# A four-layer graph network: wide layer fed from the normalised rows, linear branch's products inside the adjacency loop

## The diff under test

In layer 1 TensorE now transposes the rows as soon as ScalarE has normalised them, and VectorE applies the scale and shift per partition while it moves the turned bank from PSUM. The same scale and shift on the untransposed rows, which the residual sum needs, follow two banks behind. GpSimd's addition waits for these rows and no longer for the last transposes. TensorE waits for two marks on `o_all` before it writes the PSUM banks that the sums of attention were read from. In layer 2 the 25 products with `W_lin` leave the stretch ahead of the loop: one is made ahead of each window's products, all in PSUM bank 7, and VectorE adds biases and the own term one and two windows behind, between two builds of adjacency blocks.

```diff
--- before.py
+++ after.py
@@ -231,7 +231,7 @@
                 'L2_gnn_b_gcn', 'L2_gnn_b_lin', 'L3_gnn_b2']
         rows = sb("rows", [P, len(ROWS), D])
         COLS = ['L0_gnn_b1', 'L0_gnn_b2', 'L0_gnn_gamma', 'L0_gnn_beta', 'L3_gnn_b1',
-                'L3_gnn_gamma', 'L3_gnn_beta']
+                'L3_gnn_gamma', 'L3_gnn_beta', 'L1_gnn_g1', 'L1_gnn_b1']
         cols = sb("cols", [P, len(COLS) + HC])
         col = {n: cols[:, i:i + 1] for i, n in enumerate(COLS)}
         bf1 = [cols[:, len(COLS) + c:len(COLS) + c + 1] for c in range(HC)]
@@ -822,7 +822,7 @@
             for s in range(STEPS2):
                 pool.tensor_scalar(onehot2[:, s * P:(s + 1) * P], iota_node[:, :], rel[:, s:s + 1], None, ALU.is_equal).then_inc(sem("merge_onehot"), 1)
 
-            pool.wait_ge(sem("x1T_mm"), NB)
+            pool.wait_ge(sem("x1"), NB)
             pool.tensor_tensor(w3(bufA), w3(bufA), rows[:, 3:4, :].to_broadcast([P, NW, D]), ALU.add).then_inc(sem("x1_bf2"), 1)
             pool.wait_ge(sem("table_stored"), 14 * 16)
             gather(1, h3_rows, D, sem("e_added"))
@@ -1542,6 +1542,13 @@
             v.wait_ge(sem("deg_sqrt"), 1)
             step(v.reciprocal(dinv[:, :], dinv[:, :]))
 
+            def x1_turned(b):
+
+                c0, n_ = BANKS[b]
+                v.wait_ge(sem("x1T_mm"), b + 1)
+                v.tensor_scalar(bufB[:, c0:c0 + n_], ps[:, b % 2 * BANK:b % 2 * BANK + n_], col['L1_gnn_g1'], col['L1_gnn_b1'],
+                                ALU.mult, ALU.add).then_inc(sem("x1T_out"), 1)
+
             v.wait_ge(sem("biases_in"), UNROLL)
             for b, (c0, n_) in enumerate(BANKS):
                 w0, w1 = tiles_of(b)[0], tiles_of(b)[-1] + 1
@@ -1549,22 +1556,25 @@
                 step(v.tensor_tensor(w3(bufA)[:, w0:w1, :], h[:, w0:w1, :], w3(ps[:, c0:c0 + n_]), ALU.add))
                 if b in part_ends:
                     settle()
-                    ln_part(2, w3(bufA), part_ends.index(b))
-
-            def x1_turned(b):
-                c0, n_ = BANKS[b]
-                v.wait_ge(sem("x1T_mm"), b + 1)
-                v.tensor_copy(bufB[:, c0:c0 + n_], ps[:, b % 2 * BANK:b % 2 * BANK + n_]).then_inc(sem("x1T_out"), 1)
-            for b, (c0, n_) in enumerate(BANKS):
+                    v.sem_inc(sem("o_all"), 1)
+                    p = part_ends.index(b)
+                    ln_part(2, w3(bufA), p)
+                    if p == len(PARTS) - 1:
+                        for done in PARTS[0]:
+                            x1_turned(done)
+
+            def x1_rows(b):
                 w0, w1 = tiles_of(b)[0], tiles_of(b)[-1] + 1
-                v.wait_ge(sem("normed"), 2 * NW + w1)
                 a = w3(bufA)[:, w0:w1, :]
                 step(v.tensor_tensor(a, a, rows[:, 1:2, :].to_broadcast([P, w1 - w0, D]), ALU.mult))
                 settle()
                 v.tensor_tensor(a, a, rows[:, 2:3, :].to_broadcast([P, w1 - w0, D]), ALU.add).then_inc(sem("x1"), 1)
-                if b:
-                    x1_turned(b - 1)
-            x1_turned(NB - 1)
+            for b in range(NB):
+                if b not in PARTS[0]:
+                    x1_turned(b)
+                    x1_rows(b - len(PARTS[0]))
+            for b in range(NB - len(PARTS[0]), NB):
+                x1_rows(b)
 
             v.wait_ge(sem("x1_bf2"), 1)
             for b, (c0, n_) in enumerate(BANKS):
@@ -1599,16 +1609,17 @@
 
             step(v.tensor_tensor(rows[:, 6, :], rows[:, 6, :], rows[:, 7, :], ALU.add))
             settle()
-            for w in range(NW):
-                c0 = product_bank(NW + w)
+            v.wait_ge(sem("g2_out"), NW)
+
+            def add_linear(w):
+
                 v.wait_ge(sem("lin_mm"), w + 1)
-                v.tensor_tensor(w3(bufB)[:, w, :], ps[:, c0:c0 + D], rows[:, 6, :], ALU.add).then_inc(sem("lin_out"), 1)
-
-            v.wait_ge(sem("lin_out"), NW)
-            v.wait_ge(sem("g2_out"), NW)
-            for w in range(NW):
+                v.tensor_tensor(w3(bufB)[:, w, :], ps[:, B7:B7 + D], rows[:, 6, :], ALU.add).then_inc(sem("lin_out"), 1)
+
+            def add_own(w):
+
+                v.wait_ge(sem("lin_out"), w + 1)
                 step(v.scalar_tensor_tensor(w3(bufB)[:, w, :], w3(bufA)[:, w, :], dinv[:, w:w + 1], w3(bufB)[:, w, :], ALU.mult, ALU.add))
-            settle()
 
             def convolved(b):
                 c0, n_ = BANKS[b]
@@ -1627,9 +1638,17 @@
                     v.wait_ge(sem("s2_mm"), w - 1)
                 for part in range(2):
                     adjacency(v, NW + w, sem("a2_made"), part)
+                add_linear(w - 1)
+                if w >= 2:
+                    add_own(w - 2)
                 b, past = divmod(w - 2, 4)
                 if b >= 0 and past == 3:
+                    settle()
                     convolved(b)
+            add_linear(NW - 1)
+            add_own(NW - 2)
+            add_own(NW - 1)
+            settle()
             for b in range((NW - 2) // 4, NB):
                 convolved(b)
 
@@ -2240,8 +2259,10 @@
                     i = b * HC + c
                     if i >= 5:
                         pe.wait_ge(sem("ffn1_out"), i - 4)
+                    elif i in (0, 2):
+                        pe.wait_ge(sem("o_all"), NB + (2 if i == 0 else 3))
                     pe.matmul(ps[:, product_bank(i):product_bank(i) + n], Wt[:, W_F1 + c, :], bufB[:, c0:c0 + n], start=True, stop=True).then_inc(sem("ffn1_mm"), 1)
-            turn_and_multiply(w3(bufA), lambda b: pe.wait_ge(sem("x1"), b + 1), sem("x1T_mm"), sem("x1T_out"), 0, widen)
+            turn_and_multiply(w3(bufA), all_normed(2 * NW), sem("x1T_mm"), sem("x1T_out"), 0, widen)
             pe.wait_ge(sem("ffn1_out"), NB * HC)
             for b in range(NB):
                 for w in tiles_of(b):
@@ -2251,21 +2272,18 @@
                 i.then_inc(sem("ffn_mm"), 1)
 
 
-            def convolve(i_):
-
-                w = i_ % NW
-                if 5 <= i_ < NW + 5:
-                    pe.wait_ge(sem("g2_out"), i_ - 4)
-                elif i_ >= NW + 5:
-                    pe.wait_ge(sem("lin_out"), i_ - NW - 4)
-                pe.matmul(ps[:, product_bank(i_):product_bank(i_) + D], hT[:, w * P:(w + 1) * P], Wt[:, W_GCN if i_ < NW else W_LIN, :],
-                          start=True, stop=True).then_inc(sem("gcn_mm") if i_ < NW else sem("lin_mm"), 1)
+            def convolve(w):
+
+                if w >= 5:
+                    pe.wait_ge(sem("g2_out"), w - 4)
+                pe.matmul(ps[:, product_bank(w):product_bank(w) + D], hT[:, w * P:(w + 1) * P], Wt[:, W_GCN, :],
+                          start=True, stop=True).then_inc(sem("gcn_mm"), 1)
             turn_and_multiply(h, all_normed(4 * NW), sem("hT_mm"), sem("hT_out"), NB, each_window(convolve))
-            for i_ in range(NW, 2 * NW):
-                convolve(i_)
             pe.wait_ge(sem("g2_out"), NW)
-            pe.wait_ge(sem("lin_out"), NW)
             for w in range(NW):
+                if w:
+                    pe.wait_ge(sem("lin_out"), w)
+                pe.matmul(ps[:, B7:B7 + D], hT[:, w * P:(w + 1) * P], Wt[:, W_LIN, :], start=True, stop=True).then_inc(sem("lin_mm"), 1)
                 pe.wait_ge(sem("a2_made"), w + 1)
                 for b in range(NW):
                     i = pe.matmul(ps[:, w * P:(w + 1) * P], adj[w % 2][:, b * P:(b + 1) * P], w3(bufA)[:, b, :], start=b == 0, stop=b == NW - 1)
```

## What the kernel has to compute

```python
def L1(x, ...):                       # attention layer, then the wide part
    ...
    x1 = _layernorm(x + attn, g1, b1)               # normalise, * g1 + b1
    ffn = gelu(x1 @ Wf1 + bf1) @ Wf2 + bf2          # 128 -> 512 -> 128
    return _layernorm(x1 + ffn, g2, b2)

def L2(x, edge_index, W_gcn, b_gcn, W_lin, b_lin):
    h = x @ W_gcn
    dinv = rsqrt(max(deg, 1))
    conv = segment_sum(h[src] * (dinv[src] * dinv[dst])[:, None], dst) + b_gcn   # with self-loops
    lin = x @ W_lin + b_lin
    return relu(conv + lin)

h = relu(layernorm(x)); x = x + L1(h, ...)
h = relu(layernorm(x)); x = x + L2(h, ...)
```

## Baseline

| | us |
|---|---|
| median of 3 runs | 1938.96 (1934.46 to 1946.04) |
| the profiled execution | 1946.16 |
| span of the profile | 1944.6 |
| TensorE matmul busy | 1674.9 (86%) |
| VectorE busy | 1381.6 (71%) |
| ScalarE busy | 586.5 (30%) |
| GpSimd busy | 840.1 (43%) |
| matmuls of the adjacency loop, L2271 | 142.1 (1250 matmuls) |
| layer 1 from its residual sum to the last wide product | 1150.6 to 1193.1 |
| adjacency loop, first product to last | 1259.8 to 1408.3 |

### Profiler output for the unedited kernel

One profiled execution on the slowest core, in us unless ns is written; L12 is line 12 of the kernel. 1 busy time (PEld: TensorE's weight loads), 2 busy tenths in 40 slices (PEclk: granted clock), 3 DMA queues, 4 the chain that ended last, 5 costly groups with the idle time before them and its releaser, 6 DMA issues.

```text
span 1944.6 us, 42306 instructions
## 1 busy us (share of the span) xinstructions
PE 1674.9 (86%) x12235; PEld 1535.1 (79%) x12236; DVE 1381.6 (71%) x3104; ACT 586.5 (30%) x1339; POOL 840.1 (43%) x888
## 2 busy tenths in 40 slices
PE   4756999996699999999999849599979988888886
PEld 2444888885599899998998837499978888888885
DVE  5896888857668758586587473977677766777774
ACT  1355333335135435354354125300011111111112
POOL 1000000001777777777677101000067777777772
PEclk9755999998559769698598579799989999999998
DMA  3223555532445445454442010044344444444442
GB/s 100 85 84 119 170 167 167 167 110 74 121 124 134 131 116 136 123 137 130 111 127 82 1 58 1 1 130 142 116 116 123 117 114 117 119 116 117 120 116 65
DMA packets 192117, 214.15 MB, mean 110 GB/s; under 512 B 34532, under 2 KB 170854, under 8 KB 192006
## 3 DMA queue, kind: packets, MB, share of 16 engines
q1 hardware_dynamic: 158566, 129.77, 22.7%
q0 software_dynamic: 33440, 82.96, 15.7%
HBM read 174.80 MB, written 37.81 MB: 109 GB/s over the span
## 4 chain that ended last, share of the span: by engine, by line
PE 51%; POOL 18%; issue 13%; DVE 12%; DMA 4%; ACT 2%; DVEq 0%; POOLq 0%; SPq 0%; ACTq 0%
POOL gath L756 13%; PE ps L2189 9%; PE ps L2098 7%; PE ps L2076 7%; PE ps L2271 6%; PE ps L2153 6%; PE ps L2193 3%; PE ps L2192 3%; DMA gath<-h_rows,idx_stage 2%; POOL gath L741 2%; POOL scratch L741 2%; DVE onehot L1209 2%; PE ps L2250 1%; DVE stat L848 1%; PE ps L2243 1%
## 5 line engine op out<-in xcount | busy, mean ns | idle before, releaser
L756 POOL DMA_INDIRECT gath<-h_rows,idx_stage x385 | 377.4, 980 | 341.2 <-DMA h_rows<-h 224.1
L741 POOL DMA_INDIRECT gath<-qv_rows,idx_stage x220 | 216.2, 983 | 431.9 <-DMA qv_rows<-qkv 358.5
L2282 PE MATMUL ps<-h,scratch 128*128 128x128 f32 x2750 | 325.9, 280 | 4.3 <-DVE scratch L1646 3.9
L2282 PEld LDWEIGHTS ps<-h,scratch 128*128 128x128 f32 x2750 | 321.4, 197 | 5.4 <-DVE scratch L1646 4.8
L1646 DVE TENSOR_TENSOR scratch<-score,ps 128x3200 f32<-128x3200 f32 x55 | 191.7, 3487 | 85.9 <-PE ps L2297 82.5
L741 POOL DMA_INDIRECT scratch<-qv_rows,idx_stage x220 | 211.3, 960 | 74.3 <-issue 61.4
L1776 ACT ACTIVATE qkv<-ps 128x800 uint16 x152 | 127.2, 837 | 223.6 <-PE ps L2098 223.6
L1873 ACT ACTIVATE gath<-gath 128x512 f32<-128x512 f32 x110 | 69.0, 630 | 394.5 <-DVE gath L1670 388.7
L2153 PE MATMUL ps<-qkv,hT 128*128 x880 | 165.2, 346 | 21.1 <-DVE hT L1352 20.7
L2297 PE MATMUL ps<-onehot,gath 128*128 128x128 f32 x880 | 124.7, 292 | 59.7 <-DVE onehot L880 38.3
L1209 DVE TENSOR_TENSOR onehot<-iota,score 128x1024 f16<-128x1024 f16 (+1 forms) x254 | 151.4, 637 | 19.0 <-PE ps L2098 17.3
(11 more groups left out here) (336 smaller groups left out, 2746.1 us busy)
## 6 DMA issues: line engine op xcount, KB each, us to landing
gath<-sums_rows SPq DMA_DIRECT2D x200, 200.0 KB, 2.9
sums_rows<-qkv SPq DMA_DIRECT2D x152, 200.0 KB, 1.9
gath<-in_edge_attr SPq DMA_DIRECT2D x440, 64.0 KB
score<-dst_rows SPq DMA_DIRECT2D x110, 128.0 KB
gath<-h_rows,idx_stage POOLq DMA_INDIRECT x385
gath<-qv_rows,idx_stage POOLq DMA_INDIRECT x220
scratch<-qv_rows,idx_stage POOLq DMA_INDIRECT x220
score<-edge_src SPq DMA_DIRECT2D x55, 64.0 KB, 3.1
```

The lines of the kernel that those rows point to most:

```text
L741: pool.indirect_dma_start(of_group(j)[:, u, :], None, qv_rows[:, :], bass.IndirectOffsetOnAxis(ap=idx_stage[:, j // RING, i:i + 1], axis=0 ...
L756: pool.indirect_dma_start(gath[:, i, 0:width], None, table[:, :], bass.IndirectOffsetOnAxis(ap=idx_stage[:, j // RING, i:i + 1], axis=0)). ...
L2282: i = pe.matmul(ps[:, B7:B7 + D], sel_home[home][:, b * P:(b + 1) * P], h[:, b, :], start=b == 0, stop=b == NW - 1)
```

## On the chip

The kernel needs nearly the same time, 0.4% less.

| | before | after |
|---|---|---|
| median us, 22 runs each | 1942.05 (1932.53 to 1966.12) | 1933.32 (1920.86 to 1949.61) |
| ratio | | 0.996, 95% interval 0.9941 to 0.998 |
| span of the profile, us | 1944.6 | 1930.4 |

The kernel became 0.4% faster. On 1942.05 us that is 7.8 us, with an interval of 3.9 to 11.5 us. The ratio is estimated over all the runs and is not the quotient of the two medians, which differ by 8.7 us.

A forecast was written before the change was run, and what follows sets the result against it. TensorE fills most of the span, but the change acts at two places where it waits for VectorE. Gains of 2.2 us (wide layer) and 4.7 us (adjacency loop) sum to 6.9 us, from 1938.96 to 1932.0 us, range 1925.0 to 1939.0.

The forecast's parts named there:

- 2.2 us in the wide layer: Wide layer: first wide product 3.0 us earlier, less 0.8 us for its slower start; net gain 2.2 us.
- 4.7 us at the adjacency loop: Adjacency loop: gains of 9.7 and 1.8 us, less costs of 5.5 and 1.3 us; net gain 4.7 us.
- An earlier start of the loop: Adjacency loop: window 0 starts at about 1254.5 and window 1 at about 1260.3 instead of 1270.03, 9.7 us earlier.
- The slow window behind the idle stretch: Adjacency loop: window 1 took 7.4 us against 5.6 for the next; without TensorE's idle stretch 1.8 us go.
- The products moved into the loop: Adjacency loop: TensorE is full, so two more matmuls per window add 24 x 0.23 = 5.5 us.
- VectorE at the windows with statistics: Adjacency loop: VectorE's sums are hidden except at two windows with statistics, charged 0.65 us each, 1.3 us.
- 3.0 us earlier: Wide layer: turned copy comes at 1164.6, so the first product starts at about 1165.3 instead of 1168.32.
- a slower first product: Wide layer: first product's slow start (4.83 us against 3.60) grows by 0.8 us, without transposes just ahead.
- The rival: Adjacency loop: the single bank's round trip costs 0.6 us in 24 windows, 14 us, giving 1946 us; no separate chance.

## Looking back

### Why the prediction was right, and where its terms were off

The forecast was 1932.0 us, 0.36% less than the 1938.96 of the first runs, made of 2.2 us in the wide layer and 4.7 us at the adjacency loop. The median measured was 1933.32 us and the ratio 0.996 (0.9941 to 0.998), 7.8 us less with 3.9 to 11.5 as interval.

That 1932.0 lies only 1.3 us from the measured median is in part luck. The forecast started from 1938.96 us, the median of three executions, and 22 gave 1942.05, 3.1 us more. The gain it named was 0.7 to 0.9 us too small, as costs in the loop were taken too high and the gain in the wide layer a little too high.

**Main cause.** The adjacency loop no longer waits for VectorE's two passes of linear sums, 5.4 and 6.7 us. In layer 2 VectorE made these sums ahead of the block of adjacency counts that TensorE needs for its second window (window 1). They now lie between the blocks, in VectorE's waits. In the traces the stretch from the last move of a graph product to the end of the loop fell from 154.22 to 148.66 us. With only this part of the change it was 148.66 us too, so the 5.6 us are this part's. The wide layer, where TensorE now transposes rows ahead of their scale and shift, adds 2.0 us, the difference of the means over three traces of each form. Together that is 7.6 us, which fits the timing. Neither part can be told from zero or from the other by timing alone: alone they came to ratios of 0.9968 (0.994 to 0.9996) for the wide layer and 0.9981 (0.9951 to 1.0011) for the loop. The attribution rests on the traces, each read from an anchor.

**An earlier start of the loop, 9.7 us forecast.** It measured 9.65 us: window 1 started 15.98 us after the last move before, and 6.33 us after. The wait named by the trace was the true one, VectorE's build of block 1 behind the sums.

**The slow window behind the idle stretch, 1.8 us forecast.** The forecast put this to the idle stretch and named no cause beyond it. Window 1 took 7.38 us before and 5.58 after. Ahead of it TensorE had stood idle for 4.4 us, and the granted clock was 0.79 over the window, so part of it ran at 1.2 GHz and the rest at 2.4 GHz. With TensorE kept busy in the gap of the kernel before, and nothing else changed, the granted clock was 1.00 and the window took 5.89 us, although the loads still ran at 163 GB/s. So 1.5 of the 1.8 us are the clock, not contention with the loads. The other 0.3 us is a restart behind a wait of TensorE's: the window behind a wait for statistics took 5.89 us as well, at a granted clock of 1.00. In the changed kernel such a window took 5.58 us under loads of 189 GB/s, and the product ahead of it, first behind the wait, 0.49 us instead of 0.22. The Trainium skill, page "TensorE: Matmul & The Clock Gate", part 1 on the HAM clock gate, says that the throttled state is the default and that activity releases it. The trace agrees: 0.79 behind the idle stretch, 1.00 with work in its place.

**The products moved into the loop, 5.5 us forecast as a cost.** Each costs 0.22 us and a window comes every 5.81 us instead of 5.58, so the mechanism holds. The term was 0.4 us too large: 24 products were charged at 0.23 us, but the one ahead of window 1 was already in the start of that window, and 23 x 0.22 is 5.1 us. That they are paid in full was tested by making each twice: 6.03 us a window. Only around the two windows with statistics was part absorbed, so the loop grew by 4.70 us where 25 products of 0.22 us would be 5.5.

**VectorE at the windows with statistics, 1.3 us forecast as a cost.** This term was mis-sized most, about double. VectorE's own stretch grew by 0.79 us, from 12.04 us (1310.91 to 1322.95) to 12.83 (1293.44 to 1306.27), a little more than the 0.65 forecast. But the forecast charged that growth in full on top of the moved products, and TensorE has more to do in the same time: two more products of 0.22 us, and they fill part of the wait. What is left is 0.79 - 0.44, some 0.35 us each and 0.7 us in all, and TensorE's wait grew from 0.96 to 1.31 us.

With these sizes the loop's sum is 9.65 + 1.8 - 5.1 - 0.7 = 5.65 us, within 0.1 us of the 5.56 that the traces show, against 4.7 forecast.

**The wide layer, 3.0 us earlier less 0.8 us for a slower first product.** The step from the end of the statistics to the first wide product shrank by 2.84 us over three traces of each form, from 3.78 or 3.79 in each to 0.94 or 0.95. The forecast left out that the copy with scale and shift takes about 0.1 us more (0.81 us against 0.69) and that the mark VectorE now sets on a semaphore behind the sums of each part holds the statistics up by 0.15 us three times. Over the traces the first wide product comes 2.6 us earlier, 0.2 of which is chance in the 50 matmuls with `W_O`, attention's output weight, ahead of it. The first product itself took 5.18 us on average before (4.83 to 5.51) and 5.82 after (5.09 to 6.21), 0.6 us longer where 0.8 was forecast. TensorE now stands idle for 4.3 us just ahead of it, where the transposes ran before. The granted clock over this product was 0.64 to 0.74 in the three traces of the old form and 0.58 to 0.71 in those of the new one, so all six ran it partly at 1.2 GHz; that the idle stretch is what lengthened it was not tested by itself. Net 2.0 us against 2.2 forecast.

**The rival.** A single PSUM bank handed back and forth could have cost a round trip in every window and made the kernel slower. In 22 of the 24 hand-overs it costs nothing: VectorE has taken the product of a window about 2 us before that window's 50 matmuls end, and the next linear product starts straight behind them. At the two windows with statistics TensorE does wait for the bank. VectorE sums the last product only after it has built the next block, and TensorE starts 0.26 us behind that block (1306.06 to 1306.32) instead of 0.04 before. That 0.2 us is part of the 0.35 us above.

**A wait that moved and cost nothing.** In the wide layer GpSimd's addition of the bias to all of `bufA`, 6.95 us, now waits for the scaled rows. It ends at 1191.95, and VectorE's first sum behind the wide layer waits for it, not for TensorE:

```profile
1191.99 0.69 DVE L1582 TENSOR_TENSOR scratch<-scratch,ps 128x512 f32<-128x512 f32 x1 [7.07 <-POOL scratch L826]
1193.98 0.69 DVE L1582 TENSOR_TENSOR scratch<-scratch,ps 128x512 f32<-128x512 f32 x1 [1.31 <-PE ps L2271]
```

From the second bank on VectorE waits for TensorE again: its sum starts 7.45 us after the first product with the wide layer's second weight, as before (1193.99 to 1201.44), so the last sum is not late.

### What to carry to other kernels

Work that fits into an engine's waits inside a loop was nearly free there and cost its full length ahead of the loop; but ask which engine is full in that loop, as the matmuls that moved with it were paid in full, 0.22 us a window. When an engine's idle stretch goes, read the first instructions behind it too: here they gave back another 1.8 us, by the clock and a restart. And where the change is a few tenths of a per cent, measure each stage from an instruction just ahead of it: the spans differed by 14.2 us, and 6.15 us of that lay ahead of everything that the change reordered.

### What the runs showed that was not expected

The start of VectorE's reciprocal of `dinv`, ahead of everything that the change reordered, lay between 1134.37 and 1150.16 us in six traces. Three of these kernels load two more columns of constants at the start; the other three have the same code up to there and still lay between 1134.37 and 1147.63. So stages that are the same move by 13 us or more from one execution to the next, well above the whole gain.

The 50 matmuls with `W_O`, attention's output weight, took 6.52 to 7.61 us in the same six traces, with the same transposes and waits ahead of them. Their length follows the granted clock: 0.88 over the 6.52 us of the kernel before and 0.75 over the 7.58 us of the kernel after. The slower 1.2 GHz thus ends at a different point of the same code from one execution to the next, and a single pair of traces can mis-size a stage behind it by a microsecond.
